# The output projection moved between two halves of a product on TensorE, and a rounding moved ahead of the squares on ScalarE

## The chip, the cores and the metric

The kernel runs on one core of a Trainium2 chip. The metric is the device time of one execution in microseconds (us); three runs of the kernel before were timed, and one further execution was profiled. The engines are named as in the profile: PE is TensorE's matmul, PEld its load of weights, DVE is VectorE, ACT is ScalarE, POOL is GpSimd and SP is SyncE, which here issues all the transfers.

## The reference

The input x has 16 sequences of 256 rows and 256 columns. The reference computes one layer of two parts, each with a residual and a layernorm:

```python
q = x @ Wq; gate = softmax(x @ Wg)
for i in range(3):
    scores = (q @ (x @ Wk[i]).T) * (decay_i ** max(t-s-1, 0) * causal)
    blended += gate[..., i:i+1] * (scores @ (x @ Wv[i]))
x = layernorm(x + blended @ Wo * out_scale)
h = silu(x @ w_gate) * (x @ w_up)            # 256 -> 1024
h = keep the 2 largest |h| of every 4 neighbours
x = layernorm(x + h @ w_down)                # 1024 -> 256
```

## The kernel before

**Tiling.** The 16 sequences are worked in 8 chunks of two, 512 rows or four tiles of 128 rows each. A product in fp32 is made of three matmuls: each operand is split into a rounded high part (made by ACT, names that end in `_h`) and the rest (the low part, `_l`, made mostly by DVE), and high x high, high x low and low x high are added in PSUM. So a product step waits for an ACT rounding and then for a DVE subtraction.

**Turns.** Every engine has its instructions written out by hand in a function `turn(c)`, one turn per chunk. Turn c does three things at once: the feedforward part of chunk c, the attention and first layernorm of chunk n = c + 1, and the first products (queries and keys, `qk`) of chunk c + 2. Turns 0 to 5 have all three (`turn_more`); turn 6 has no chunk c + 2, and turn 7 is the last and has only feedforward. Each engine works through its own list in order; semaphores alone tie the lists together. No scheduler reorders anything.

**TensorE around the change.** `gate_up(c, g, m)` makes one block of 128 of the 1024 inner columns for all 512 rows: six matmuls of 512 columns into a gate bank (`ps_g`), then six into an up bank (`ps_u`). Inner columns come in two groups g of four blocks m. After `gate_up(c, 1, 1)` PE transposes the attention's blend (`turn_blend`), ACT copies it to SBUF as `blT`, and `project(n)` multiplies it by `Wo` in eight matmuls of 256 columns into the two banks `ps_a`. Then come `gate_up(c, 1, 3)`, the first two blocks of the down projection (`down`), `qk` of chunk c + 2, another `down`, the eight transposes of the normalised x (`x1T`), and a last `down`. `gate_up` has an argument `between`, a function that is called between the gate half and the up half; it was already used for a score product.

**The other engines.** DVE's list in this stretch is: `hs_low(c, 0, 0)`, `times_up(c, 1, 2)` (silu of the gate times the up bank, shown as h_all at L673), `residual1(n)` (four additions of `ps_a` to xin with row sums), `hs_low(c, 0, 1)` (L616), `times_up(c, 1, 3)`, `xT_low` (two low parts of the next transposed x, xT_l at L616), `pair_up` steps (hi_p, first_wins), and between those the two `qk_low`. POOL turns the row sums into the mean (`nmean`), and after ACT's four squares into `rstd` and `shift`. ACT rounds the next transposed x (`xT_high`, two roundings), makes the silu of each gate bank, the magnitudes of h (habs) and the squares, and then normalises two of the four tiles of x; POOL normalises the other two.

**What waits for what here.** `qk` of PE waits for both `xT_low` of DVE, these for `xT_high` of ACT. `times_up` waits for the up bank. `residual1` waits for the projection but stands behind `times_up(c, 1, 2)` in DVE's list. The squares wait for `nmean`, `nmean` for all four additions of `residual1`. `x1T` of PE waits for the normalised x of ACT and POOL, and for both `qk_low`, which empty the two banks that it writes.

Of the kernel before, what the change touches and what calls it, by code (L numbers as in the profile page):

```python
# [18 lines left out]
NT = CB * T // P  # L19
# [25 lines left out]
def preceding(c):  # L45
    return Chunk(c.c - 1, 1 - c.par, c.half + c.par - 1)


def following(c):
    return Chunk(c.c + 1, 1 - c.par, c.half + c.par)  # L50
# [14 lines left out]
def seq_postln_kernel(nc, x, x_t, wq, wk, wv, wo, wg, decay_logits, out_scale, w_gate, w_up, w_down, exponents, out):  # L65
# [5 lines left out]
    with ExitStack() as ctx:  # L71
# [350 lines left out]
        def _(act):  # L422
            def high(dst, src, signal):
                act.activation(dst, src, ACT.Copy).then_inc(signal, 1)  # L424
# [4 lines left out]
            def xT_high(n):  # L429
                act.wait_ge(xT_loaded[n.par], (n.half + 1) * 16 * KT)  # L430
                for k in range(KT):
                    high(xT_h[:, k], xT_in[n.par][:, k], xT_hi)

            def qk_high(n, k):
                act.wait_ge(qk_done, n.c * 2 + k + 1)
                high((qk0, k12)[k][:, 0], ps_a[k][:], qk_hi)

            def v_copy(n, banks=ps_a):
                for k in range(PAIRS):
                    act.wait_ge(v_done, n.c * PAIRS + k + 1)  # L440
                    high(v_sb[:, 2 * k:2 * k + 2], banks[k][:, 0:2 * VG].rearrange("p (t v) -> p t v", t=2), v_ready)

            def bl_high(n):
                act.wait_ge(blended, n.c * CB + CB)
                high(blhl[:, :, 0], bl[:], bl_hi)

            def blT_copy(n):
                act.wait_ge(blT_done, n.c + 1)
                high(blT[:], ps_a[0][:], blT_ready)

            def x1T_high(n):
                for k in range(KT):
                    act.wait_ge(x1T_done, n.c * KT + k + 1)
                    high(x1T_h[n.par][:, k], ps_a[k][:], x1T_hi)

            def silu(c, g, m):
                k = c.c * 8 + (g * GRP + m)
                act.wait_ge(g_done, k + 1)
                act.activation(sil[m % 2], ps_g[m % 2][:], ACT.Silu).then_inc(sil_ready, 1)  # L459

            def magnitude(c, g, m, reused=True):
                act.wait_ge(h_ready, c.c * 8 + (g * GRP + m + 1))
                if reused:
                    act.wait_ge(both_done, c.c * 4 + g * 2)
                act.activation(habs[:, m], h[g][:, m], ACT.Abs).then_inc(abs_ready, 1)  # L465

            def hs_high(c, g, k):
                act.wait_ge(hs_ready, c.c * 4 + (g * 2 + k + 1))
                high(hs_h[g][:, 2 * k:2 * k + 2], h[g][:, 2 * k:2 * k + 2], hs_hi)
# [6 lines left out]
            def squares(c, r, nmean, nmean_ready, ssq, ssq_done, tiles=range(NT), part=0):  # L476
                act.wait_ge(nmean_ready, c.c + (1 + part))
                for t in tiles:
                    act.activation(square[:, t], r[:, t], ACT.Square, bias=nmean[:, t:t + 1],  # L479
                                   accum_out=ssq[:, t:t + 1]).then_inc(ssq_done, 1)  # L480
# [7 lines left out]
            def squares1(n, tiles=range(NT)):  # L488
                squares(n, xin[n.par], nmean1, nmean1_ready, ssq1, ssq1_done, tiles)

            def norm1(n, stored_before=True):
                if stored_before:
                    act.wait_ge(y_stored[n.par], n.half * 16)
                normalise(n, xin[n.par], rstd1, shift1, shift1_ready, x1[n.par], x1_ready, ACT_TILES)

            def squares2(c, tiles=range(NT), part=0):
                squares(c, x1[c.par], nmean2, nmean2_ready, ssq2, ssq2_done, tiles, part)
# [5 lines left out]
            def turn(c, first=False, turn_more=True):  # L503
                p, n = preceding(c), following(c)
                silu(c, 0, 0)
                if not first:
                    hs_high(p, 1, 0)
                    hs_high(p, 1, 1)
                magnitude(c, 0, 0, not first)
                v_copy(n)  # L510
                silu(c, 0, 1)
                magnitude(c, 0, 1, not first)
                silu(c, 0, 2)
                magnitude(c, 0, 2, not first)
                silu(c, 0, 3)
                magnitude(c, 0, 3, not first)
                silu(c, 1, 0)
                bl_high(n)
                if not first:
                    squares2(p)  # L520
                silu(c, 1, 1)
                blT_copy(n)
                magnitude(c, 1, 0)
                hs_high(c, 0, 0)
                silu(c, 1, 2)
                magnitude(c, 1, 1)
                hs_high(c, 0, 1)
                silu(c, 1, 3)
                magnitude(c, 1, 2)
                squares1(n, range(NT // 2))  # L530
                if turn_more:
                    xT_high(following(n))
                squares1(n, range(NT // 2, NT))
                magnitude(c, 1, 3)
                if turn_more:
                    qk_high(following(n), 0)
                norm1(n, not first)
                if turn_more:
                    qk_high(following(n), 1)
                x1T_high(n)  # L540
# [339 lines left out]
        def _(pe):  # L880
# [71 lines left out]
            def project(n, banks=ps_a):  # L952
                pe.wait_ge(blT_ready, n.c + 1)
                for t in range(NT):
                    dst = banks[t // 2][:, (t % 2) * V:(t % 2 + 1) * V]
                    pe.matmul(dst, blT[:, t * P:(t + 1) * P], wo_h[:], start=True, stop=False)
                    mm = pe.matmul(dst, blT[:, t * P:(t + 1) * P], wo_l[:], start=False, stop=True)
                    if t % 2:
                        mm.then_inc(wo_done, 1)
# [7 lines left out]
            def gate_up(c, g, m, reused=True, between=None):  # L967
                j = c.c * 8 + (g * GRP + m)
                if reused:
                    pe.wait_ge(h_ready, j - 1)  # L970
                halves = ((0, ps_g[m % 2], g_done), (1, ps_u[m % 2], u_done))
                for w, bank, done in halves:
                    for k in range(KT):
                        mm = gate_up_product(c, g, m, w, bank, k)
                    mm.then_inc(done, 1)
                    if w == 0 and between:
                        between()

            def gate_up_product(c, g, m, w, bank, k):
                return split_product(bank[:], (wgu_h[:, w, k, g, m], wgu_l[:, w, k, g, m]),  # L980
                                     (x1T_h[c.par][:, k], x1T_l[c.par][:, k]), k == 0, k == KT - 1)
# [30 lines left out]
            def turn(c, first=False, turn_more=True, last=False):  # L1012
                p, n = preceding(c), following(c)
                first_gate_up(c, not first)
                if not last:
                    v(n)
                gate_up(c, 0, 1, not first)
                gate_up(c, 0, 2, True, None if last else lambda: scores(n, 0))
                if not last:
                    retrieve(n, 0)  # L1020
                    scores(n, 1)
                gate_up(c, 0, 3)
                if not last:
                    retrieve(n, 1)
                    scores(n, 2)
                if last:
                    last_turn_end(c)
                    return
                for m in range(GRP):
                    if not first:  # L1030
                        down(p, 1, m)
                    retrieve(n, m + 2)
                    if m + 3 < HEADS:
                        scores(n, m + 3)
                gate_up(c, 1, 0)
                gate_up(c, 1, 1)
                turn_blend(n)
                gate_up(c, 1, 2)
                project(n)
                gate_up(c, 1, 3)  # L1040
                down(c, 0, 0, not first)
                down(c, 0, 1, not first)
                if turn_more:
                    qk(following(n))
                down(c, 0, 2, not first)
                for k in range(KT):
                    x1T(n, k, turn_more)
                down(c, 0, 3, not first)
# [64 lines left out]
```

## Time and profile before

| what | value |
|---|---|
| median of three runs | 456.62 us (456.26 to 456.97) |
| the profiled execution | 457.42 us |
| its span, from first to last instruction | 455.6 us |
| mean granted TensorE clock | 0.941 of full speed |
| busy share of the span: PE, DVE, ACT, POOL | 89%, 72%, 45%, 32% |
| length of a turn in the middle (turns 2 to 4) | 49.0 us |

The time of the profiled execution is 1.8 us more than its span, which lies around the program. A share of busy time is a mean over stages: before about 57 us the kernel loads and splits weights, from there to about 400 us the turns 0 to 6 run, and the last turn with its drain follows. Turn 1, from about 108 to 157 us, is the one whose rows are quoted below; turns 2 to 4 repeat it at a distance of 49.0 us.

### The profile page before, as it was taken

Reading aid. Unit: us, or ns where it says so; the run is one execution under the profiler, and the core shown is the slowest. Engines: PE = TensorE matmul, PEld = TensorE weight load, DVE = VectorE, ACT = ScalarE, POOL = GpSimd, SP = SyncE. Lnnn points to the kernel's source line nnn. Section 1 sums busy time; section 2 is a strip of 40 time slices with the busy share of each in tenths; the row PEclk is TensorE's granted clock in tenths of the full one; section 3 lists DMA queues with packets and bytes.
Section 4 is the critical chain, followed back from the end, with each engine's and each line's share of the span. In section 5 each row is a group of like instructions: output and inputs, shape, how many; then the busy total and the mean of one; then the engine's idle time right before and its main releaser. Section 6 shows DMA issues by size and latency. Waiting matters only on the chain.

```text
span 455.6 us, 6954 instructions
## 1 busy us (share of the span) xinstructions
PE 406.8 (89%) x2464; PEld 360.2 (79%) x2464; DVE 327.7 (72%) x552; ACT 202.8 (45%) x408; POOL 144.1 (32%) x207
## 2 busy tenths in 40 slices
PE   2592798899999999999999999999999999899970
PEld 1492587788898889888988889888988898788960
DVE  2248425778679795979687867888697958687990
ACT  3444432173507551664237351755167424644334
POOL 2405205111326223540526132622263053713005
PEclk9855689799999999999999999999999999999995
DMA  6790250006100430026001700141003200100002
GB/s 190 166 354 0 54 153 2 0 2 169 40 0 17 123 118 2 0 69 187 0 0 46 202 5 0 46 110 53 0 1 87 76 2 1 47 0 1 0 1 92
DMA packets 22287, 27.53 MB, mean 60 GB/s; under 512 B 4596, under 2 KB 17399, under 8 KB 22263
## 3 DMA queue, kind: packets, MB, share of 16 engines
q1 hardware_dynamic: 22262, 27.22, 21.3%
q8 instruction: 15, 0.25, 0.2%
q14 instruction: 10, 0.07, 0.0%
HBM read 12.52 MB, written 4.20 MB: 37 GB/s over the span
## 4 chain that ended last, share of the span: by engine, by line
PE 54%; DVE 15%; POOL 11%; ACT 7%; issue 7%; SPq 3%; DMA 2%; POOLq 0%; DVEq 0%; ACTq 0%
ACT square L479 5%; PE ps_a L925 4%; PE ps_g L884 4%; PE ps_y L1005 4%; PE ps_u L884 4%; PE ps_g L885 4%; PE ps_g L886 4%; PE ps_u L885 4%; PE ps_u L886 4%; POOL rstd L345 4%; PE ps_y L1007 3%; PE ps_y L1006 3%; PE ps_a L943 3%; PE ps_a L942 3%; PE ps_a L884 3%
## 5 line engine op out<-in xcount | busy, mean ns | idle before, releaser
L459 ACT ACTIVATE sil_all<-ps_g 128x512 f32<-128x512 f32 x64 | 37.9, 593 | 120.8 <-PE ps_g L886 120.8
L673 DVE TENSOR_TENSOR h_all<-sil_all,ps_u 128x512 f32<-128x512 f32 x64 | 43.8, 684 | 34.1 <-PE ps_u L886 29.3
L1005 PE MATMUL ps_y<-wd_h,hs_h 128*128 128x256 f32 x224 | 64.5, 288 | 0.0
L1007 PE MATMUL ps_y<-wd_h,hs_l 128*128 128x256 f32 x224 | 62.5, 279 | 0.0
L1006 PE MATMUL ps_y<-wd_l,hs_h 128*128 128x256 f32 x224 | 62.5, 279 | 0.0
L465 ACT ACTIVATE habs<-h_all 128x512 f32<-128x512 f32 x64 | 40.0, 625 | 31.5 <-DVE h_all L673 29.2
L884 PE MATMUL ps_g<-x1T_h,wgu_h 128*128 128x512 f32 x128 | 53.4, 417 | 0.7 <-DVE x1T_l L616 0.7
L884 PE MATMUL ps_u<-x1T_h,wgu_h 128*128 128x512 f32 x128 | 51.4, 402 | 0.0
L885 PE MATMUL ps_g<-x1T_l,wgu_h 128*128 128x512 f32 x128 | 51.3, 401 | 0.0
L886 PE MATMUL ps_g<-x1T_h,wgu_l 128*128 128x512 f32 x128 | 51.2, 400 | 0.0
L885 PE MATMUL ps_u<-x1T_l,wgu_h 128*128 128x512 f32 x128 | 51.0, 398 | 0.0
L886 PE MATMUL ps_u<-x1T_h,wgu_l 128*128 128x512 f32 x128 | 50.9, 398 | 0.0
L424 ACT ACTIVATE hs_h<-h_all 128x1024 fp32r<-128x1024 f32 (+1 forms) x34 | 34.1, 1007 | 30.1 <-DVE h_all L706 18.4
L1005 PEld LDWEIGHTS ps_y<-wd_h,hs_h 128*128 128x128 f32 x224 | 42.2, 188 | 0.6
L1006 PEld LDWEIGHTS ps_y<-wd_l,hs_h 128*128 128x128 f32 x224 | 42.1, 188 | 0.6
L1007 PEld LDWEIGHTS ps_y<-wd_h,hs_l 128*128 128x128 f32 x224 | 42.0, 188 | 0.0
L616 DVE TENSOR_TENSOR hs_l<-h_all,hs_h 128x1024 fp32r<-128x1024 f32 (+1 forms) x32 | 36.4, 1159 | 4.9 <-ACT hs_h L424 4.8
L313 POOL TENSOR_TENSOR zexp<-v_sb,zmax 128x12 f32<-128x12 f32 x8 | 1.7, 208 | 109.3 <-DVE zmax L630 109.3
L637 DVE TENSOR_TENSOR sw<-ps_a,wmask 128x384 f32<-128x384 f32 x42 | 23.3, 555 | 16.1 <-PE ps_a L925 16.1
L331 POOL TENSOR_TENSOR bl<-gated 128x128 f32<-128x128 f32 x16 | 8.2, 511 | 83.3 <-DVE gated L643 83.3
L886 PEld LDWEIGHTS ps_g<-x1T_h,wgu_l 128*128 128x128 f32 x128 | 24.6, 192 | 6.0
L886 PEld LDWEIGHTS ps_u<-x1T_h,wgu_l 128*128 128x128 f32 x128 | 24.3, 190 | 6.0
(143 smaller groups left out, 1024.0 us busy)
## 6 DMA issues: line engine op xcount, KB each, us to landing
xT_in<-in_x_turned SPq DMA_DIRECT2D x16, 256.0 KB, 3.8
xin<-in_L_attn_x SPq DMA_DIRECT2D x8, 512.0 KB, 3.6
qdup<-qk SPq DMA_DIRECT2D x16, 256.0 KB, 3.9
kst<-k SPq DMA_DIRECT2D x32, 128.0 KB, 2.8
out_y<-x SPq DMA_DIRECT2D x7, 512.0 KB, 2.9
kst<-qk SPq DMA_DIRECT2D x16, 128.0 KB, 3.8
h_all<-in_L_ffn_w_gate SPq DMA_DIRECT2D x1, 1024.0 KB, 6.2
h_all<-in_L_ffn_w_up SPq DMA_DIRECT2D x1, 1024.0 KB, 8.1
```

What stands on the lines that cost most here:

```text
L424: act.activation(dst, src, ACT.Copy).then_inc(signal, 1)
L459: act.activation(sil[m % 2], ps_g[m % 2][:], ACT.Silu).then_inc(sil_ready, 1)
L465: act.activation(habs[:, m], h[g][:, m], ACT.Abs).then_inc(abs_ready, 1)
L616: dve.tensor_tensor(dst, src, high_part.bitcast(F32), ALU.subtract).then_inc(signal, 1)
L637: dve.tensor_tensor(sw[u % 2][:], bank[:, 0:SC], wmask[:, u % NK], ALU.mult).then_inc(masked, 1)
L673: dve.tensor_tensor(h[g][:, m], sil[m % 2], ps_u[m % 2][:], ALU.mult).then_inc(h_ready, 1)
L884: pe.matmul(dst, wh, xh, start=first, stop=False)
L885: pe.matmul(dst, wh, xl, start=False, stop=False)
L886: return pe.matmul(dst, wl, xh, start=False, stop=last)
L1005: pe.matmul(dst, hs_h[g][:, m, cols], wd_h[:, g, j], start=opens, stop=False, skip_group_check=True)
L1006: pe.matmul(dst, hs_h[g][:, m, cols], wd_l[:, g, j], start=False, stop=False, skip_group_check=True)
L1007: mm = pe.matmul(dst, hs_l[g][:, m, cols], wd_h[:, g, j], start=False, stop=closes, skip_group_check=True)
```

## The change

On PE, `project(n)` is no longer called after `gate_up(c, 1, 2)` but inside it, between its gate half and its up half. On ACT, `xT_high` is called before `silu(c, 1, 3)`, no longer between the second and the third square. No instruction of work is added or removed and no transfer is touched.

```diff
@@ ACT, turn(c) @@
                 silu(c, 1, 2)
                 magnitude(c, 1, 1)
                 hs_high(c, 0, 1)
+                if turn_more:
+                    xT_high(following(n))
                 silu(c, 1, 3)
                 magnitude(c, 1, 2)
-                squares1(n, range(NT // 2))
-                if turn_more:
-                    xT_high(following(n))
-                squares1(n, range(NT // 2, NT))
+                squares1(n)
                 magnitude(c, 1, 3)
                 if turn_more:
                     qk_high(following(n), 0)
@@ PE, turn(c) @@
                 gate_up(c, 1, 0)
                 gate_up(c, 1, 1)
                 turn_blend(n)
-                gate_up(c, 1, 2)
-                project(n)
+                gate_up(c, 1, 2, True, lambda: project(n))
                 gate_up(c, 1, 3)
```

PE's list in one turn, at the block m = 2 of the second group; `ps_g0` and `ps_u0` are that block's gate and up banks, `ps_a0` and `ps_a1` the projection's, `ps_g1` the next block's gate bank. Before:

```order
L885 MATMUL ps_u0<-x1T_l0,wgu_h 128x512
L886 MATMUL ps_u0<-x1T_h0,wgu_l 128x512
L956 MATMUL ps_a0<-wo_h,blT 128x256
L957 MATMUL ps_a0<-wo_l,blT 128x256
L956 MATMUL ps_a0<-wo_h,blT 128x256
L957 MATMUL ps_a0<-wo_l,blT 128x256
L956 MATMUL ps_a1<-wo_h,blT 128x256
L957 MATMUL ps_a1<-wo_l,blT 128x256
L956 MATMUL ps_a1<-wo_h,blT 128x256
L957 MATMUL ps_a1<-wo_l,blT 128x256
L884 MATMUL ps_g1<-x1T_h0,wgu_h 128x512
```

And the same place after the change (two lines fewer stand above it in the file's ACT part, so that its line numbers differ by one):

```order
L884 MATMUL ps_g0<-x1T_l0,wgu_h 128x512
L885 MATMUL ps_g0<-x1T_h0,wgu_l 128x512
L955 MATMUL ps_a0<-wo_h,blT 128x256
L956 MATMUL ps_a0<-wo_l,blT 128x256
L955 MATMUL ps_a0<-wo_h,blT 128x256
L956 MATMUL ps_a0<-wo_l,blT 128x256
L955 MATMUL ps_a1<-wo_h,blT 128x256
L956 MATMUL ps_a1<-wo_l,blT 128x256
L955 MATMUL ps_a1<-wo_h,blT 128x256
L956 MATMUL ps_a1<-wo_l,blT 128x256
L883 MATMUL ps_u0<-x1T_h0,wgu_h 128x512
```

The eight matmuls of the projection have moved ahead of the six matmuls of the up half; the gate half ahead of them and the next block behind stand where they stood.

ACT's list in the same turn, from the second `hs_high` to the first `qk_high`; here the change is shown as a piece of the difference (REGISTER_ALU and ISA rows are the waits of the loop):

```order
 L424 ACTIVATE hs_h0<-h_all 128x1024
-L458 REGISTER_ALU
-L459 ACTIVATE sil_all<-ps_g1 128x512
-L465 ACTIVATE habs<-h_all 128x512
-L479 ACTIVATE square,ssq1<-xin0,nmean1 128x256 x2
 L430 ISA
 L424 ACTIVATE xT_h<-xT_in1 128x512 x2
-L479 ACTIVATE square,ssq1<-xin0,nmean1 128x256 x2
+L458 REGISTER_ALU
+L459 ACTIVATE sil_all<-ps_g1 128x512
+L465 ACTIVATE habs<-h_all 128x512
+L479 ACTIVATE square,ssq1<-xin0,nmean1 128x256 x4
```

The two roundings of xT_h have moved ahead of the silu of block 3, a magnitude and two squares, and the four squares now follow each other.

## Rows read from the trace of the kernel before

**Rows 1.** Waits of PE, whole run: who waited for whom, us, times, longest.

```profile
PE ps_a L884 <- DVE xT_l L616: 1.8, 6, 0.3
```

**Rows 2.** Stretch of one middle turn: busy us of each engine, PE's clock, DMA.

```profile
157.60:206.60 49.00, 48.66 (x311) 43.29 (x310) 39.21 (x67) 22.99 (x48) 17.27 (x24) 1.00 0.22 60
```

**Rows 3.** PE in order of time, turn 1: start us, us, instruction, [idle before].

```profile
143.44 0.39 PE L886 MATMUL ps_u<-x1T_h,wgu_l 128*128 128x512 f32 x1
143.67 0.28 PE L956 MATMUL ps_a<-wo_h,blT 128*128 128x256 f32 x1
...
144.62 0.39 PE L884 MATMUL ps_g<-x1T_h,wgu_h 128*128 128x512 f32 x1
...
147.19 0.40 PE L886 MATMUL ps_u<-x1T_h,wgu_l 128*128 128x512 f32 x1
...
150.13 0.28 PE L1007 MATMUL ps_y<-wd_h,hs_l 128*128 128x256 f32 x1
150.73 0.49 PE L884 MATMUL ps_a<-xT_h,wqk_h 128*128 128x512 f32 x1 [0.32 <-DVE xT_l L616]
```

**Rows 4.** DVE in order of time, turn 1.

```profile
143.18 1.23 DVE L616 TENSOR_TENSOR hs_l<-h_all,hs_h 128x1024 fp32r<-128x1024 f32 x1 [0.57 <-ACT hs_h L424]
144.32 0.68 DVE L673 TENSOR_TENSOR h_all<-sil_all,ps_u 128x512 f32<-128x512 f32 x1
144.91 0.42 DVE L653 SCALAR_TENSOR_TENSOR xin<-ps_a,xin 128x256 f32<-128x256 f32 x1
...
146.29 1.24 DVE L616 TENSOR_TENSOR hs_l<-h_all,hs_h 128x1024 fp32r<-128x1024 f32 x1
147.69 0.69 DVE L673 TENSOR_TENSOR h_all<-sil_all,ps_u 128x512 f32<-128x512 f32 x1 [0.16 <-PE ps_u L886]
149.30 1.29 DVE L616 TENSOR_TENSOR xT_l<-xT_in,xT_h 128x512 fp32r<-128x512 f32 x2 [0.92 <-ACT xT_h L424]
...
153.06 0.69 DVE L616 TENSOR_TENSOR qk<-ps_a,qk 128x512 fp32r<-128x512 f32 x1 [0.51 <-ACT qk L424]
```

**Rows 5.** ACT in order of time, turn 1.

```profile
141.08 0.60 ACT L424 ACTIVATE blT<-ps_a 128x512 fp32r<-128x512 f32 x1 [1.13 <-PE ps_a L948]
...
146.22 0.60 ACT L459 ACTIVATE sil_all<-ps_g 128x512 f32<-128x512 f32 x1 [1.12 <-PE ps_g L886]
...
148.65 1.14 ACT L424 ACTIVATE xT_h<-xT_in 128x512 fp32r<-128x512 f32 x2
149.69 0.49 ACT L479 ACTIVATE square<-xin,nmean 128x256 bf16<-128x256 f32 x1
```

**Rows 6.** POOL in order of time: three nmean, of turns 0, 1 and 1.

```profile
97.60 1.06 POOL L338 TENSOR_SCALAR nmean<-sum 128x4 f32<-128x4 f32 x1 [11.50 <-DVE xin L653]
...
137.09 0.26 POOL L338 TENSOR_SCALAR nmean<-sum 128x4 f32<-128x4 f32 x1 [0.46 <-DVE x L653]
...
146.53 1.08 POOL L338 TENSOR_SCALAR nmean<-sum 128x4 f32<-128x4 f32 x1
```

**Rows 7.** PE in order of time: first matmul of qk, turns 0 and 5.

```profile
101.70 0.50 PE L884 MATMUL ps_a<-xT_h,wqk_h 128*128 128x512 f32 x1 [0.22 <-DVE xT_l L616]
...
346.66 0.50 PE L884 MATMUL ps_a<-xT_h,wqk_h 128*128 128x512 f32 x1 [0.25 <-DVE xT_l L616]
```

**Rows 8.** PE in order of time: three waits, before, in and after turn 6.

```profile
54.82 1.94 PE L890 MATMUL ps_a<-ident,x 128*128 128x128 f32 x8 [3.00 <-POOL x L369]
...
398.71 1.09 PE L890 MATMUL ps_a<-ident,x 128*128 128x128 f32 x8 [1.86 <-POOL x L369]
...
440.46 0.38 PE L1005 MATMUL ps_a<-wd_h,hs_h 128*128 128x256 f32 x1 [2.70 <-DVE hs_l L616]
```

**Rows 9.** Waits between 142 and 157 us, PE's weight loads.

```profile
PEld ps_a L890 <- DVE k L616: 0.3, 1, 0.3
```

**Rows 10.** Two short stretches: PE busy us, PE's clock, DMA share, GB/s.

```profile
54.00:56.00 2.00, 1.18 (x6) 0.50 0.99 197
...
60.00:62.00 2.00, 2.00 (x10) 0.83 0.97 308
```

## The prediction

> **What bounds the kernel now.** I read the waits of TensorE first, since it is the engine with the largest busy share, and then one middle turn row by row on each engine. In a middle turn PE is busy for 48.66 of 49.00 us at the full clock (2.4 GHz) [rows 2]: in turns 0 to 5 the kernel goes as fast as PE's own work lets it, and only what shortens PE's idle can win time. PE has one such wait in each of six turns, for the low part of the next transposed x, 1.8 us in all [rows 1]. Seen in order of time in turn 1: the last matmul of the second `down` block starts at 150.13, the first of `qk` at 150.73 [rows 3]. A turn without a wait would have the usual step of 256 columns there, which the projection shows: eight matmuls from 143.67 to 144.62, 0.95 us or 0.12 each [rows 3]. So 0.48 is lost, and 0.10 more because the first matmul after the wait takes 0.49 where one in a run takes 0.39 [rows 3]. The price of the wait is 0.58 in turn 1. The same two starts lie 0.60 to 0.61 apart in turns 2 to 4, three more of these.
>
> Who is late? DVE waited 0.92 for ACT's rounding before its first xT_l at 149.30, so it is not DVE but ACT [rows 4]. ACT's two roundings stood in the middle of the squares, from 148.65 [rows 5], and the squares wait for `nmean`.
>
> **The moved rounding on ACT.** Ahead of the silu of block 3 ACT sits idle for 1.12 us until PE's gate bank is done at 146.22; the two roundings take 1.14 [rows 5]. They fit into that hole: the silu comes at most 0.02 later, and what uses it, `times_up(c, 1, 3)`, waits for the later up half. xT_h is now ready at about 146.2 in place of 149.8. Cost nothing; the cover is the hole, and if it were gone, the silu would be 1.04 later (one rounding pair from 148.65 to the next square at 149.69 [rows 5]). The four squares behind lose the pair from their midst, so their end comes 1.04 earlier against their start.
>
> **The moved projection on PE.** PE issues the same matmuls in another order. A step of 512 columns is 0.23 (143.44 to 143.67 [rows 3]), a half of six 1.40, so the projection would start at 143.67 − 1.40 = 142.27, and the up half ends 0.95 later. The new wait is the one for `blT` at 142.27 in place of 143.67: ACT's copy of it runs from 141.08 to 141.68 [rows 5], so 0.6 is left and the wait costs nothing. Queued behind it on PE would be the up half and all else; every 0.1 of lateness beyond 0.6 would cost 0.1 a turn. No fill is added: the steps into and out of the projection were 0.23 and 0.12 already.
>
> What does get later is DVE. It takes up the up bank 0.50 after the last matmul on it started (147.19 to 147.69 [rows 3, 4]). For block 2 that start moves from 143.44 to 144.39, so `times_up(c, 1, 2)` starts at 144.89, not 144.32: 0.57 later. Behind it stand `residual1`, `hs_low` and `times_up(c, 1, 3)` in DVE's list, so the projection, though done earlier, is picked up later. By the starts in the trace [rows 4]: times_up to residual 0.59, residual to hs_low 1.38, hs_low to the next 1.14 (143.18 to 144.32). That puts residual1 at 145.48, hs_low at 146.86, times_up(c, 1, 3) at 148.00 (it was 147.69), and xT_l, which now waits for nothing but its turn, 0.60 on at 148.60 in place of 149.30. From xT_l to `qk` it took 1.43 (149.30 to 150.73 [rows 3, 4]): `qk` could start at 150.03, and PE's `down` is done at 150.13 + 0.12 = 150.25. The wait is gone with 0.22 to spare. The bounds of this term: nothing, if DVE is another 0.8 late, and the whole 0.58 a turn, more than which PE's own work does not allow. I take the whole, since the chain is summed from spacings of the same instructions.
>
> **Nmean.** One place needs a choice. `nmean`, four columns wide, takes 1.08 at 146.53 and 0.26 at 137.09; in turn 0 it takes 1.06 although POOL had been idle for 11.50 [rows 6]. So the long time is not that of POOL's queue; the long ones start behind DVE's hs_low (146.29 to 147.53, [rows 4]) and end just after it, at 147.61. DVE starts hs_low right behind residual1 in both kernels, so I take nmean 0.57 later as well. If nmean were free of hs_low after the change, it would run 0.25 behind the start of hs_low (146.29 to 146.53) for 0.26, and be ready at 147.37, 0.24 earlier than now. The Trainium skill (SBUF — State Buffer, Who interferes with whom) says that a VectorE instruction with two inputs in SBUF and a GpSimd instruction that reads SBUF exclude each other, and that the one issued first holds the port to its end. By that rule hs_low keeps winning and nmean comes late; by the other reading turn 6, below, would win 0.24 instead of losing 0.57. The rows of turn 0 agree with the rule.
>
> With nmean 0.57 later and the squares 1.04 shorter, their end and `shift` come 0.47 earlier in turns 0 to 5, while `qk` and its rounding come 0.58 earlier; DVE's first qk_l at 153.06 waited 0.51 for ACT [rows 4], so its pair work, which comes earlier by 0.47 too, stays ahead. The rest of the turn moves as one.
>
> **The other turns.** Turn 0 and turn 5 wait 0.22 and 0.25 in place of 0.32 [rows 7], so they give 0.48 and 0.51. In turn 6 there is no next x, hence no `qk` and no rounding to take out of the squares, and the transposes `x1T` wait for the normalised x: 1.86 us at 398.71 [rows 8]. That chain starts at residual1, which is 0.57 later, and nothing behind it is shorter. PE waits 2.43 there: a loss of 0.57.
>
> **The sum**: 4 x 0.58 + 0.48 + 0.51 − 0.57 = 2.74 us. Against the profiled execution, 457.42, that is 454.68; it ran 0.80 above the median of the runs, 456.62, and against that the sum is 453.88.
>
> **Rivals.**
>
> *Part of the wait stays.* The margin of 0.22 rests on six spacings in a row on DVE. If xT_l is some 0.5 later than I have it, half of the gain is left: about 6 x 0.28 − 0.57 = 1.1, or 455.5 us. For it speaks that two of the items ahead of xT_l are now late; against it, that all of them were seen back to back at these spacings.
>
> *The wait moves on to the transposes (slower).* `x1T` already waits 0.3 for the second qk_l [rows 9], which follows a long pair step on DVE. If DVE's pair steps did not come earlier with `qk`, because the magnitude behind the squares on ACT is late, PE would start `qk` earlier and wait for the same time at x1T. Then turns 0 to 5 give nothing and only turn 6's loss is left: 456.62 + 0.57 = 457.2. It decides when the pair step ends after ACT's qk rounding, that is if the squares end more than 0.5 later than I have them; against it stands the 1.04 that leaves the squares.
>
> *The clock falls in turn 6.* After the wait of 3.00 at 54.82 the granted clock is 0.50, the lower level (1.2 GHz), and back at full between 60 and 62 (0.83 there on the mean, so at about 60.7) [rows 10]; the eight transposes took 1.94. After 1.86 and 2.70 they took 1.09, and a down matmul 0.38 [rows 8]: the clock stayed. A wait of 2.43 lies between two that kept it. If it falls, PE works some 5.9 us at half speed and loses 2.95: 453.88 + 2.95 = 456.8. The Trainium skill (TensorE: Matmul & The Clock Gate, HAM oscillation) warns of waits that put the clock back so that its return is paid again; the row of 54.82 agrees, the two others bound it.
>
> **How the numbers follow.** The forecast has a chance of 0.74, with 453.3 to 454.6 as its own range (turn 6's loss missing on one side, a fifth of the gain on the other); the partly kept wait 0.12; the wait moved on 0.07; the clock 0.07. The predicted time is 453.9. The range 453.2 to 455.7 takes in the forecast and most of the partly kept wait. A change of 0.2% is 0.9 us, about what a measurement tells from no change: below 455.7 lie the forecast and two thirds of the first rival, 0.82; the other rivals end within 0.9 of the time before or, together, above it: 0.14 and 0.04.
>
> **What would show it.** PE's wait for xT_l gone from turns 0 to 5, and turns of 48.4 us; residual1 of turn 1 some 0.57 later against its gate half; ACT's idle before the fourth silu filled by xT_h; a wait of about 2.4 before x1T of turn 6 with the clock at 1.00. Wrong would be a first xT_l that still waits for ACT, a `qk` that waits for a late DVE, a new wait before the projection for blT, or a longer wait at x1T in turns 0 to 5.

## The result

The changed kernel took 456.09 us in the median (454.53 to 457.81, 22 runs), the kernel before on the same chips 458.26 us (456.26 to 461.54, 22 runs). The ratio is 0.9946, with an interval of 0.9925 to 0.9967: faster by about half a per cent, 2.5 us by the ratio. The forecast was a ratio of 453.88 / 456.62 = 0.994. In absolute time the forecast of 453.9, with a range up to 455.7, missed: the median of the 22 runs of the kernel before stands 1.64 us above that of the three that were known and are among them, and both kernels scatter by 3 to 5 us.

The profiled execution took 457.22 us with a span of 455.4, only 0.2 below the span before. So the two profiles alone seem to say that nothing was won; where the time went has to be read stage by stage. A good mark is the start of the blend's transposes in each turn's list of PE, which stand ahead of everything that the change touches in the turn. The table gives it for turn 0 (the stretch ahead of the change), the length of the six turns from there to the same mark of turn 6, and the rest, with the label of the run; all from rows of PE in order of time.

| profile | to the mark of turn 0 | six turns | one turn | mark of turn 6 to the end |
|---|---|---|---|---|
| before | 91.51 | 293.96 | 48.99 | 70.13 |
| before, second (e9) | 93.38 | 293.83 | 48.97 | 70.09 |
| the change | 93.77 | 290.97 | 48.50 | 70.66 |
| the change, second (e10) | 94.05 | 291.07 | 48.51 | 70.68 |
| ACT's part alone (e1) | 93.81 | 289.74 | 48.29 | 71.75 |
| PE's part alone (e2) | 93.25 | 297.37 | 49.56 | 70.78 |
| before, matmuls added in turn 0 (e3) | 90.09 | 293.97 | 49.00 | 70.14 |
| the change, matmuls added in turn 0 (e4) | 90.33 | 291.01 | 48.50 | 70.66 |
| ACT's part, matmuls added in turn 0 (e5) | 88.36 | 289.69 | 48.28 | 71.65 |
| the change, old place in turn 6, added (e6) | 89.92 | 291.10 | 48.52 | 71.68 |
| before, added in three places (e7) | 89.32 | 293.87 | 48.98 | 70.11 |
| ACT's part, added in three places (e8) | 88.31 | 289.73 | 48.29 | 70.16 |

The change took 2.99 us out of the six turns and added 0.53 behind them, net 2.46; by the second profiles it is 2.76 and 0.59, net 2.17. In the first profile of the changed kernel the stretch ahead of turn 0's mark was 2.26 longer and hid this.

**The profile after.** Of PE's waits between 57 and 402 us (who waited for whom, us, times, longest), the six for xT_l [rows 1] are gone, and no wait for blT stands there:

```profile
PE ps_a L940 <- DVE sw L636: 2.7, 4, 0.7
PE ps_a L889 <- POOL x L369: 2.4, 1, 2.4
PE ps_g L883 <- DVE x1T_l L615: 1.1, 1, 1.1
```

PE in order of time in turn 1, at the places of [rows 3] (the turn's mark is 1.78 later than before):

```profile
143.82 0.39 PE L885 MATMUL ps_g<-x1T_h,wgu_l 128*128 128x512 f32 x1
144.05 0.28 PE L955 MATMUL ps_a<-wo_h,blT 128*128 128x256 f32 x1
...
145.00 0.39 PE L883 MATMUL ps_u<-x1T_h,wgu_h 128*128 128x512 f32 x1
...
146.16 0.39 PE L885 MATMUL ps_u<-x1T_h,wgu_l 128*128 128x512 f32 x1
...
151.91 0.28 PE L1006 MATMUL ps_y<-wd_h,hs_l 128*128 128x256 f32 x1
152.03 0.40 PE L883 MATMUL ps_a<-xT_h,wqk_h 128*128 128x512 f32 x1
...
156.25 1.40 PE L889 MATMUL ps_a<-ident,x 128*128 128x128 f32 x8
```

The projection runs 0.95 us between the two halves, with the usual step of 0.23 into it. `qk` starts 0.12 after the last down matmul, without a wait and without a long first matmul: 0.40.

DVE in order of time, as [rows 4]:

```profile
146.67 0.69 DVE L672 TENSOR_TENSOR h_all<-sil_all,ps_u 128x512 f32<-128x512 f32 x1 [0.49 <-PE ps_u L885]
147.27 0.42 DVE L652 SCALAR_TENSOR_TENSOR xin<-ps_a,xin 128x256 f32<-128x256 f32 x1
...
148.65 1.22 DVE L615 TENSOR_TENSOR hs_l<-h_all,hs_h 128x1024 fp32r<-128x1024 f32 x1
149.78 0.68 DVE L672 TENSOR_TENSOR h_all<-sil_all,ps_u 128x512 f32<-128x512 f32 x1
150.38 1.29 DVE L615 TENSOR_TENSOR xT_l<-xT_in,xT_h 128x512 fp32r<-128x512 f32 x2
...
154.88 1.46 DVE L682 TENSOR_TENSOR first_wins<-habs 128x1024 bf16<-128x1024 f32 x1
```

residual1 stands behind a `times_up` that waits 0.49 for the later up half, and xT_l follows with no wait for ACT. ACT and POOL, as [rows 5, 6]; the roundings fill the hole ahead of the silu, the squares wait 0.87 for nmean, and nmean again takes 1.06 although POOL was idle ahead of it:

```profile
146.76 1.15 ACT L424 ACTIVATE xT_h<-xT_in 128x512 fp32r<-128x512 f32 x2
148.00 0.60 ACT L459 ACTIVATE sil_all<-ps_g 128x512 f32<-128x512 f32 x1
...
149.99 0.51 ACT L479 ACTIVATE square<-xin,nmean 128x256 bf16<-128x256 f32 x1 [0.87 <-POOL nmean L338]
```

```profile
148.89 1.06 POOL L338 TENSOR_SCALAR nmean<-sum 128x4 f32<-128x4 f32 x1 [0.66 <-DVE xin L652]
...
154.17 1.09 POOL L369 TENSOR_SCALAR x<-xin,rstd,shift 128x256 f32<-128x256 f32 x2 [0.26 <-POOL shift L347]
```

In turn 6 PE's wait before the transposes has grown from 1.86 [rows 8] to 2.41, the eight transposes take 1.09 and the granted clock is 1.00 in every row from 390 to 412 us, so it stayed at its upper level:

```profile
398.53 1.09 PE L889 MATMUL ps_a<-ident,x 128*128 128x128 f32 x8 [2.41 <-POOL x L369]
```

What made the stretch ahead longer shows in short stretches of PE (length, busy us and instructions of PE, PEld, DVE, ACT, POOL, then the granted clock). After:

```profile
80.00:82.00 2.00, 1.35 (x8) 1.16 (x7) 1.29 (x3) 0.00 (x0) 0.83 (x1) 0.54 0.00 0
88.00:90.00 2.00, 2.00 (x6) 1.57 (x5) 0.00 (x0) 0.87 (x2) 0.27 (x1) 0.50 0.00 0
90.00:92.00 2.00, 2.00 (x9) 1.59 (x9) 1.93 (x4) 0.03 (x1) 0.00 (x0) 0.90 0.00 0
```

And before:

```profile
80.00:82.00 2.00, 1.62 (x10) 1.50 (x10) 1.45 (x2) 0.00 (x0) 0.00 (x0) 0.79 0.00 0
88.00:90.00 2.00, 2.00 (x10) 1.62 (x9) 2.00 (x4) 0.00 (x0) 0.00 (x0) 1.00 0.00 0
```

In turn 0, where PE waits four times for DVE's mask (2.7 us in all), the clock falls between 80 and 82 us in both; it is back at full from 88 before the change and only after 90 with it. By such rows it is at the lower level there for 6.8 us in the first profile of the kernel before and for 10.2 us in that of the change; at half speed the 3.4 us more are worth up to 1.7 of the 2.26. The longer wait for x1T_l, 1.1 in place of 0.7, would be another 0.4. Nothing that the change touches has run by then.

### The profile page after: what moved, and what is told of

Read it like the earlier page. It is cut to its first block, busy times and chain, and to the rows that moved or that the text cites. A ratio compares the mean times of both kernels' runs of the same rounds, so it can differ in the third digit from the quotient of the medians.

```text
span 455.4 us, 6954 instructions
## 1 busy us (share of the span) xinstructions
PE 405.6 (89%) x2464; PEld 360.3 (79%) x2464; DVE 327.3 (72%) x552; ACT 202.8 (45%) x408; POOL 143.6 (32%) x207
## 4 chain that ended last, share of the span: by engine, by line
PE 73%; DVE 12%; ACT 3%; POOL 3%; SPq 3%; issue 2%; DMA 2%; POOLq 0%; DVEq 0%; ACTq 0%
PE ps_g L883 7%; PE ps_u L883 6%; PE ps_g L884 6%; PE ps_g L885 6%; PE ps_u L885 6%; PE ps_u L884 6%; PE ps_y L1004 5%; PE ps_y L1006 4%; PE ps_y L1005 4%; PE ps_a L924 4%; PE ps_a L942 3%; PE ps_a L941 3%; PE ps_a L940 2%; PE ps_a L884 2%; PE ps_a L885 2%
```

## The experiments

Two questions were tried: which edit does what (e1, e2, e5, e6), and where the scatter between executions comes from, which took the absolute forecast out of its range (e3, e4, e7 to e10). Ratios are to the kernel before on the same chip.

**ACT's part alone.** The projection is back behind the whole block:

```diff
-                gate_up(c, 1, 2, True, lambda: project(n))
+                gate_up(c, 1, 2)
+                project(n)
```

> Only ACT's rounding is moved; the projection stands where it stood. If the moved rounding alone takes PE's wait for xT_l away, and the moved projection only costs turn 6 its 0.4 us: the six waits are gone, residual1 of turn 1 starts right behind times_up as before, the wait at x1T of turn 6 stays at 1.9 us, and the time is 6 x 0.50 = 3.0 us below the kernel before, ratio about 0.993, some 0.4 us below the whole change. Rival: the two edits need each other, because xT_l still stands behind times_up and residual1 on DVE; then some of the six waits stay and the time lies between the two kernels, ratio 0.995 to 1.000.

455.12 us (7 runs), ratio 0.9898 (0.9865 to 0.9930). All six waits for xT_l are gone, so the moved rounding does it alone. The profiled run, 457.08 us, is the slowest of the seven. The turns are 48.29, not 48.50 as I took for both parts: 4.2 us less than before in six turns, not 3.0. Here the pair step first_wins ran in 1.22, and x1T in 1.16:

```profile
156.14 1.16 PE L889 MATMUL ps_a<-ident,x 128*128 128x128 f32 x8
...
396.79 1.74 PE L889 MATMUL ps_a<-ident,x 128*128 128x128 f32 x8 [1.86 <-POOL x L369]
```

```profile
154.76 1.22 DVE L682 TENSOR_TENSOR first_wins<-habs 128x1024 bf16<-128x1024 f32 x1
```

```profile
153.50 1.11 POOL L369 TENSOR_SCALAR x<-xin,rstd,shift 128x256 f32<-128x256 f32 x2 [0.26 <-POOL shift L347]
```

POOL's normalisation has ended at 154.61, ahead of first_wins. With the whole change it runs from 154.17 to 155.26, first_wins starts amid it at 154.88 and takes 1.46, and x1T, which waits for what follows first_wins, takes 1.40: the 0.24 of the one is the 0.24 of the other. The kernel before lies between the two:

```profile
153.67 1.38 DVE L683 TENSOR_TENSOR first_wins<-habs 128x1024 bf16<-128x1024 f32 x1
```

```profile
152.87 1.11 POOL L369 TENSOR_SCALAR x<-xin,rstd,shift 128x256 f32<-128x256 f32 x2 [0.26 <-POOL shift L347]
```

The normalisation reaches 0.31 into first_wins there. In the other turns the two go together too: 1.22 in all six turns of e1, where the normalisation has ended before, 1.33 at an overlap of 0.25, 1.38 at 0.31, 1.46 at 0.38 (kernel before and changed). So ACT's part alone wins the wait and, beyond the forecast, another 0.16 at x1T, from 1.32 to 1.16 in turn 1. The Trainium skill (SBUF — State Buffer, Who interferes with whom) says that of a GpSimd instruction that reads SBUF and a VectorE instruction with two SBUF inputs the one issued first goes through and the other stands; the rows agree as to which is slowed, by 0.24 here. In turn 5 of e4 it came out the other way round: first_wins took 1.22, and the second of POOL's two instructions 1.62 in place of 0.55. The row of 396.79 above shows the other surprise: in turn 6 the same wait of 1.86 as before was followed by transposes of 1.74. The clock had fallen.

**PE's part alone.** The diff of PE, without that of ACT.

> Only the projection is moved; ACT's rounding stays amid the squares. If the moved projection makes residual1 0.57 us later and nothing else: nmean, squares, rounding and xT_l come 0.57 later, PE's wait for xT_l grows from 0.32 to about 0.9 in six turns and the wait of turn 6 to 2.4: about 6 x 0.57 + 0.4 = 3.8 us slower, ratio 1.008. Rival: the projection's earlier end is used by somebody, and the kernel is no slower than before, ratio 0.998 to 1.002.

463.41 us (9 runs), ratio 1.0087 (1.0058 to 1.0116): slower, as the pricing had it. PE's waits, whole run:

```profile
PE ps_a L884 <- DVE xT_l L616: 5.1, 6, 0.9
PE ps_a L890 <- POOL x L369: 4.9, 2, 2.4
```

The six waits grew from 1.8 to 5.1 us, the turns to 49.56, and the rest behind turn 6's mark by 0.65. The moved projection by itself makes DVE's residual1 and what follows it later, and wins nothing.

**Matmuls added in turn 0, to the kernel before.** Their result is overwritten by the first down product:

```diff
                     if not first:
                         down(p, 1, m)
+                    else:
+                        for _ in range(5):
+                            pe.matmul(ps_y[0][:, 0:V], x1T_h[c.par][:, 0, 0:P], wd_h[:, 0, 0], start=True, stop=True,
+                                      skip_group_check=True)
                     retrieve(n, m + 2)
```

> The kernel before, with five matmuls of 256 columns more in each of four places of turn 0 (ahead of the score products that wait for DVE's mask), whose result is overwritten by the first down product. If the scatter of the times and the 6.8 us at the lower clock in turn 0 come from PE's four waits there: the clock stays at its upper level from 66 us on, the time falls by about 3 us (half of the 6.8 us), ratio 0.993, and highest less lowest shrinks from 5 to about 2 us. Rival: the clock and the scatter come from the stage before 57 us, whose waits are left alone: then the clock still falls in turn 0 or the time scatters by 5 us as before, and the time is that of before or up to 2 us above it for the added matmuls.

455.62 us (11 runs; 454.27 to 457.82), ratio 0.9917 (0.9891 to 0.9943); the kernel before beside it 459.76 (457.45 to 462.08, 19 runs). The waits in turn 0 are gone from the list of PE's waits, and the clock is full where it had been 0.79 (80 to 82 us, kernel before) and 0.50 (88 to 90 us, changed kernel):

```profile
80.00:82.00 2.00, 1.99 (x18) 1.78 (x17) 1.71 (x3) 0.00 (x0) 1.15 (x1) 1.00 0.00 0
88.00:90.00 2.00, 2.00 (x10) 1.64 (x9) 2.00 (x4) 0.60 (x1) 0.00 (x0) 1.00 0.00 0
```

With twenty matmuls more the kernel is 3.8 us faster by the ratio. The Trainium skill (TensorE: Matmul & The Clock Gate, What's actually happening) says that the low clock is the resting state and that activity lifts it; these rows agree, in that the clock no longer falls once the waits are filled. The scatter shrank from 4.6 to 3.6 us, not to the 2 expected: part of it has another place.

**The whole change with the same matmuls.**

> The whole change with the same added matmuls in turn 0. If the change's gain is independent of the clock in turn 0, its time stands 2.6 us below that of the kernel before with the same added matmuls, and both stand some 3 us below their own kernels: ratio about 0.987 to 0.988 against the kernel before. Rival: the gain depends on where the clock falls, and the two with added matmuls differ by less than 1.5 us.

453.80 us (6 runs; 452.36 to 454.28), ratio 0.9867 (0.9833 to 0.9901). Against e3 that is 1.8 us less by the medians, and 2.44 by the last two stretches of the table (293.97 + 70.14 less 291.01 + 70.66), where the first profiles of the two kernels give 2.46: the gain doesn't depend on turn 0's clock as far as these profiles show; the medians alone, with their scatter, do not tell 1.8 from 2.5.

**ACT's part alone with the same matmuls.**

> Only ACT's rounding moved, with the added matmuls in turn 0. If the moved projection costs 0.55 us in turn 6 (wait 2.41 against 1.86) and 0.2 us in each of six turns (the pair step first_wins at 1.46 against 1.22 us, slowed by POOL's normalisation that now starts 0.7 us ahead of it): 1.8 us below the whole change with the same added matmuls, ratio about 0.983 to the kernel before. Rival: the shorter turns of the profile with ACT's part alone were a chance of that execution; then both stand within 0.6 us, ratio about 0.986.

452.19 us (6 runs), ratio 0.9865 (0.9831 to 0.9898), about that of e4. The expected 0.983 did not come. The turns are 48.28 again, so the shorter turns were no chance; what is missing is behind turn 6's mark, 71.65 in place of 70.1:

```profile
391.27 1.79 PE L889 MATMUL ps_a<-ident,x 128*128 128x128 f32 x8 [1.84 <-POOL x L369]
```

The clock fell again in turn 6's wait, at a cost of about 71.65 − 70.13 = 1.5 us.

**The whole change, the projection in its old place in turn 6.**

```diff
-                gate_up(c, 1, 2, True, lambda: project(n))
+                if turn_more:
+                    gate_up(c, 1, 2, True, lambda: project(n))
+                else:
+                    gate_up(c, 1, 2)
+                    project(n)
```

> The whole change with the added matmuls in turn 0, but in turn 6 the projection stands in its old place. If turn 6 is priced by its wait at the transposes: that wait is 1.86 again, not 2.41, and turns 1 to 5 keep their 48.5 us; 0.55 us below the whole change with the added matmuls, ratio about 0.9855. Rival: the moved projection costs in every turn alone and turn 6 gives nothing back: ratio 0.9867 as without it.

451.74 us (6 runs), ratio 0.9859 (0.9819 to 0.9899). The turns keep 48.52 and the wait of turn 6 is back at 1.83, as expected. As a time the 0.55 is not to be told from nothing: the interval is wide, and in the profiled execution, one of the two slowest of the six, the clock fell here as well (transposes of 1.95):

```profile
394.25 1.95 PE L889 MATMUL ps_a<-ident,x 128*128 128x128 f32 x8 [1.83 <-POOL x L369]
```

**Matmuls added in three places.** Beside those of turn 0, twelve of 256 columns ahead of the first transposes and twelve in turn 6's wait, in a gate bank that is free there:

```diff
             qk(number(1), False)
+            for _ in range(12):
+                pe.matmul(ps_g[0][:, 0:V], xT_h[:, 0, 0:P], wqk_h[:, 0, 0:V], start=True, stop=True,
+                          skip_group_check=True)
...
                 down(c, 0, 2, not first)
+                if not turn_more:
+                    pe.wait_ge(h_ready, c.c * 8 + 7)
+                    for _ in range(12):
+                        pe.matmul(ps_g[0][:, 0:V], x1T_h[c.par][:, 0, 0:P], wd_h[:, 0, 0], start=True, stop=True,
+                                  skip_group_check=True)
```

> The kernel before with added matmuls in three places whose results are overwritten: turn 0 as above, twelve ahead of the first transposes at about 52 us, and twelve in turn 6's wait. If what scatter is left with turn 0 covered (3.5 us from lowest to highest) comes from the clock at the first gate-up products, at about 57 to 64 us: the clock stays up there, the time falls another 1 to 3 us, ratio 0.985 to 0.990, and the scatter shrinks below 2 us. Rival: it comes from the loads and weights before 50 us, or the added matmuls at the lower clock delay the transposes: no faster than with turn 0 covered alone, ratio 0.992, and the same scatter.

To the kernel before: 453.87 us (6 runs; 452.67 to 455.09), ratio 0.9891 (0.9855 to 0.9926), not clearly apart from e3's 0.9917. The cover of the start failed at its aim. The clock is at its lower level at 58 to 62 us as in most of the others:

```profile
58.00:60.00 2.00, 2.00 (x6) 1.52 (x6) 0.00 (x0) 0.00 (x0) 0.00 (x0) 0.50 0.83 183
60.00:62.00 2.00, 2.00 (x6) 1.54 (x5) 0.00 (x0) 0.60 (x1) 0.00 (x0) 0.50 0.93 306
```

**ACT's part alone with matmuls added in the same three places.**

> Only ACT's rounding moved, with the added matmuls in all three places. If gains and covers are independent: about 3 us for the rounding and 1.2 us for the quicker x1T below the kernel before with the same three covers, ratio 0.975 to 0.981, the best of all. Rival: as in the run before, the cover ahead of the first transposes delays them and the ratio is that of the one cover, 0.983.

ACT's part with all three covers: 449.91 us (6 runs; 447.82 to 451.09), ratio 0.9809 (0.9772 to 0.9847), the fastest kernel of the study and clearly below both kernels. The covered wait in turn 6 is down to 0.44, the transposes are at full clock, and the rest behind the mark is 70.16:

```profile
391.27 1.09 PE L889 MATMUL ps_a<-ident,x 128*128 128x128 f32 x8 [0.44 <-POOL x L369]
```

Against e7, which has the same covers, the six turns and the rest are 4.09 us shorter in the profiles: that is ACT's part where both keep the clock in turn 6. The cover there gave the kernel before nothing (70.14 in e3, 70.11 in e7), as its clock had not fallen in e3 either; here it gave 1.5.

**Each kernel a second time.**

> The kernel before once more, unchanged, for a second profile. If the scatter between executions of one kernel arises ahead of turn 0's projection and in turn 6, by where the clock falls and rises: turns 1 to 5 are 49.0 us each again to 0.05, and the difference of the span to 455.6 us is the difference of the start of turn 0's blend transposes (91.51 us in the first profile) plus what the clock does after turn 6. Rival: the turns themselves differ between executions; then their lengths move by 0.3 us or more each.

> The whole change once more, unchanged, for a second profile. As in the run before: turns 1 to 5 are 48.5 us each again, 0.50 below those of the kernel before, and only the stretches ahead of turn 0's blend transposes (93.77 us in the first profile) and after turn 6 differ. Rival: the 48.5 us were those of one execution.

459.12 and 457.62 us in one run each. The turns came out as 48.97 and 48.51 in the mean, within 0.02 of the first profiles. The span of the kernel before is 457.3, 1.7 above its first, and its mark of turn 0 is 1.87 later: the difference of the two executions lies ahead of turn 0's mark, in the stretch where the clock moves. From 78 to 92 us it is at the lower level for 10.2 us here and for 6.8 us in the first profile, which at half speed is worth up to 1.7 of the 1.87. The 30 further executions of the kernel before that ran beside e1 to e8 say the same: the five with a mean granted clock of 0.945 or more took 456.17 to 457.45, the three with 0.933 took 461.56 to 462.08.

## Why the prediction was wrong in its number and where it was right

- **The base under the sum** is the step that failed: "it ran 0.80 above the median of the runs, 456.62, and against that the sum is 453.88". The prediction took the median of three runs within 0.7 us of each other as the time of the kernel before, and its range has no term for how far executions of one kernel lie apart. Over 22 runs the same kernel has 458.26 and reaches 461.54; the three known runs are among its six fastest. 458.26 − 2.74 would have been 455.52, 0.6 from what was measured. The scatter was in sight: a granted clock of 0.90 over turn 0 and a fall of it between 80 and 82 us stood in the trace, and the profiled execution was 0.80 above the median. What the runs put in its place: the stretch ahead of turn 0's mark takes 91.5 to 94.1 us in the four profiles of the two kernels, for the most part by how long the clock is low in turn 0 (6.8 or 10.2 us).
- **The moved rounding** held. It fits into ACT's hole, and by itself takes away all six waits (e1).
- **The moved projection**: DVE 0.57 late was right (it starts 0.51 after the up half's last matmul started), nmean behind hs_low was right, and that it wins nothing by itself is shown by e2: 1.0087.
- **0.58 a turn** was mis-sized. From mark to mark in the first profiles, turn 0 won 0.48 and turn 5 won 0.50, as forecast (0.48 and 0.51), but turns 1 to 4 won 0.50 to 0.51 each. The wait for xT_l went whole, but "the rest of the turn moves as one" did not hold: counted from turn 1's mark, first_wins came 0.57 earlier and POOL's normalisation only 0.48, so that it reaches 0.38 into first_wins in place of 0.31. first_wins went from 1.38 to 1.46, and the transposes with the wait amid them from 1.32 to 1.40. That is the 0.08. The wait did move on to x1T, as the slower rival had it, but only for this much.
- **Turn 6**: 0.57 forecast for the wait, 0.55 measured (1.86 to 2.41), 0.53 to 0.59 in the rest behind the mark.
- **The clock rival** did not come true for the changed kernel in either profile, but its bounds were wrong. The prediction took a wait of 1.86 as one that keeps the clock; e1, e5 and e6 lost it after 1.83 to 1.86. Its price was too high: the rest behind the mark was about 1.5 us longer there, not 2.95.

## What to carry to other kernels

Before a change of half a per cent is priced against a median, ask how far executions of the same kernel lie apart and where: here the trace's stretches at the lower clock showed the place, and a ratio to the kernel before in the same session held where the absolute time did not. Split a change of two edits before it is believed: one of these two won all that was won in the turns, and the other cost there. That showed in the turns first: e4 and e5, with and without the moved projection, have the same ratio (0.9867 and 0.9865), and e5's profile shows why: it lost the clock in turn 6. And a wait of TensorE that can't be removed may be worth filling with matmuls that nobody reads, if it stands where the clock falls: it did in turn 0 and, for ACT's part alone, in turn 6. For the matmuls ahead of the first transposes no gain is shown.

## What the runs showed that was not expected

Whether the clock falls after a wait is not set by the length of that wait: in turn 6, three profiles kept the upper level through waits of 1.82 to 1.86 (before, e3, e9), three lost it after 1.83 to 1.86 (e1, e5, e6), and four kept it through 2.41 to 2.42 (the change, e2, e4, e10). Nor is it set by the order of the work: the kernel before and e1 have the same instructions in turn 6 and the same wait of 1.86, and one kept the clock and the other lost it. In turn 0, in all six profiles of kernels without the added matmuls there, the clock fell amid four waits of 0.65 to 0.72, behind the start of the second or the third; in the six with them it stayed up. What decides it at turn 6 was not settled.
